# One of three elementwise products of a small attention moved from VectorE to GpSimd

**Trace summary.** One profiled execution on the slowest core, in us unless ns is written; L12 is line 12 of the kernel. 1 busy time (PEld: TensorE's weight loads), 2 busy tenths in 40 slices (PEclk: granted clock), 3 DMA queues, 4 the chain that ended last, 5 costly groups with the idle time before them and its releaser, 6 DMA issues. The chain is left out here.

```text
span 1266.8 us, 14538 instructions
## 1 busy us (share of the span) xinstructions
PE 998.2 (79%) x5438; PEld 726.1 (57%) x5438; DVE 465.0 (37%) x959; ACT 330.2 (26%) x644; POOL 206.8 (16%) x180
## 2 busy tenths in 40 slices
PE   3679899597878888898949999379889975188970
PEld 2467778445446565354438888365544564177860
DVE  3565642213575555336932323131450242011101
ACT  1244445202434545213201111012113121022210
POOL 4870001000000000001243544300000000500014
PEclk9779999766898999986969999776899955589995
DMA  7000000002000000011564662140000001547732
GB/s 188 10 9 8 1 1 1 13 1 68 1 1 1 2 1 1 1 29 55 200 244 147 229 201 67 17 110 1 1 1 0 1 1 57 155 135 215 208 110 63
DMA packets 39996, 80.71 MB, mean 64 GB/s; under 512 B 9633, under 2 KB 28649, under 8 KB 37789
## 3 DMA queue, kind: packets, MB, share of 16 engines
q1 hardware_dynamic: 30317, 71.43, 17.9%
q0 software_dynamic: 9616, 8.44, 3.4%
HBM read 68.75 MB, written 11.05 MB: 63 GB/s over the span
## 5 line engine op out<-in xcount | busy, mean ns | idle before, releaser
L1369 DVE TENSOR_REDUCE a_negm<-ps 111x1 f32<-111x333 f32 x144 | 66.5, 498 | 15.2 <-PE ps L1298 14.3
L1286 PE MATMUL ps<-a_parts,a_stack 96*96 96x333 bf16 x288 | 59.0, 334 | 13.2 <-PEq L121 9.7
L2251 PE MATMUL ps<-bk_xt,bk_w 96*128 96x128 f32 x432 | 57.6, 295 | 11.7 <-DMA bk_b<-in_e_b 10.6
L2251 PEld LDWEIGHTS ps<-bk_xt,bk_w 96*128 96x128 f32 x432 | 54.6, 207 | 16.1 <-issue 7.6
L1353 ACT ACTIVATE a_p<-ps 111x666 int32<-111x666 f32 x72 | 51.1, 726 | 42.4 <-PE ps L1312 40.4
L1656 PE MATMUL ps<-ex_xa,ex_w 128*128 128x167 f32 x384 | 60.4, 315 | 2.1 <-DVE ex_hidden L1726 1.5
L1656 PEld LDWEIGHTS ps<-ex_xa,ex_w 128*128 128x128 f32 x384 | 57.4, 196 | 4.5 <-DVE ex_xb L1719 2.4
L1709 ACT ACTIVATE ex_silu<-ps 128x501 f32<-128x501 f32 x32 | 18.9, 590 | 148.4 <-PE ps L1664 148.4
L2293 ACT ACTIVATE bk_hidden<-ps,bk_w 128x128 f32<-128x128 f32 x108 | 31.8, 366 | 82.5 <-PE ps L2251 82.4
L1286 PEld LDWEIGHTS ps<-a_parts,a_stack 96*96 96x96 bf16 x288 | 35.8, 134 | 28.1 <-issue 11.4
L1726 DVE TENSOR_TENSOR ex_hidden<-ex_silu,ps 128x501 f32<-128x501 f32 x32 | 21.6, 677 | 71.2 <-ACT ex_silu L1709 69.8
(11 more groups left out here) (321 smaller groups left out, 1998.5 us busy)
## 6 DMA issues: line engine op xcount, KB each, us to landing
ex_w<-in_e_gu SPq DMA_DIRECT2D x16, 1152.0 KB, 10.4
bk_w<-in_e_w SPq DMA_DIRECT2D x18, 579.0 KB
bk_w<-in_e_w SPq DMA_DIRECT2D x18, 576.0 KB
ex_w<-in_e_d SPq DMA_DIRECT2D x16, 576.0 KB, 7.9
txt_w<-in_txt_w SPq DMA_DIRECT2D x4, 576.0 KB
y_rows<-pk_zr SPq DMA_DIRECT2D x2, 999.0 KB
ar_y<-y_rows SPq DMA_DIRECT2D x6, 288.0 KB, 4.9
slot_x<-rt_zeros SPq DMA_DIRECT2D x1, 1728.0 KB, 6.3
```

Source lines behind the costliest of these rows:

```text
L1286: last = nc.tensor.matmul(ps[0:STACK, index[u] % FRONT_BANKS, 0:SEQ], w["stack"][:, i, o:o + STACK], parts[:, i, k, c, fcols], start=k == ...
L1369: nc.vector.tensor_reduce(negm[:, t, 4 * ch + j:4 * ch + j + 1], ps[0:RT, index[u] % FRONT_BANKS, 0:SEQ], AX.X, ALU.max, negate=True).then ...
L2251: last = nc.tensor.matmul(ps[:, BANKS * u + f // 3, (f % 3) * SLOTB:(f % 3 + 1) * SLOTB], w1[:, u, c * FF + f * 128:c * FF + (f + 1) * 128 ...
```

**Old kernel.**

- median of 3 runs: 1270.26 us (1266.59 to 1270.86)
- profiled execution: its own time, its span: 1268.71 us, 1266.8 us
- busy: TensorE, VectorE, ScalarE, GpSimd: 998.2, 465.0, 330.2, 206.8 us
- score products, L873: 18, 14.0 us
- value products, L895: 18, 12.6 us
- patch gathers on GpSimd, L287: 42, 43.5 us, mean 1035 ns
- granted TensorE clock, mean: 0.846

**Reference program.**

```python
x = word_emb[tri] + pos_emb3[None] + type_emb[0][None, None]
x = _ln(x, emb_ln_g, emb_ln_b)
for i in range(L):                                   # L = 2, H = 192, NH = 12, dh = 16
    q = (x @ Wq[i] + bq[i]).reshape(-1, 3, NH, dh)   # k, v alike
    scores = jnp.einsum('nqhd,nkhd->nhqk', q, k) * scale + bias
    a = jax.nn.softmax(scores, -1)
    c = jnp.einsum('nhqk,nkhd->nqhd', a, v).reshape(-1, 3, H)
    x = _ln(x + c @ Wo[i] + bo[i], ln1_g[i], ln1_b[i])
    f = jax.nn.gelu(x @ W1[i] + b1[i], approximate=False)
    x = _ln(x + f @ W2[i] + b2[i], ln2_g[i], ln2_b[i])
```

**Patch.** Of each step's three score products VectorE makes the first two and GpSimd the third; of the three value products likewise. GpSimd starts the score product once the step's q, k and v are copied and the previous step's context is reduced, and the value product when VectorE signals that the weights are normalised. VectorE waits for GpSimd's product before each of the two reduces. The 42 patch gathers no longer stand in one row: five follow each score product and two each value product.

```diff
@@ gpsimd
-                    patches.gather(pool, Patches.GATHERS)
+                    for i in range(GL):
+                        g = i % WTILES
+                        pool.wait_ge(s_cp, 3 * (i + 1))
+                        if i:
+                            pool.wait_ge(s_cx, i)
+                        pool.tensor_tensor(v.prod[:, 2, :, :], bc(v.qkv[:, g, 2, 0:D], 3, 1), v.qkv[:, g, :, D:2 * D],
+                                           ALU.mult).then_inc(s_pl, 1)
+                        patches.gather(pool, 7 * i + 5)
+                        pool.wait_ge(s_norm, i + 1)
+                        pool.tensor_tensor(v.prod[:, 2, :, :].rearrange("p k (h d) -> p k h d", d=DH),
+                                           bc(v.sc[:, 2, :, :], DH, 3),
+                                           v.qkv[:, g, :, 2 * D:3 * D].rearrange("p k (h d) -> p k h d", d=DH),
+                                           ALU.mult).then_inc(s_pl, 1)
+                        patches.gather(pool, 7 * (i + 1))
@@ vector, scores(i)
-                        for q in range(3):
+                        for q in range(2):
                             ins = nc.vector.tensor_tensor(v.prod[:, q, :, :], bc(v.qkv[:, g, q, 0:D], 3, 1),
                                                           v.qkv[:, g, :, D:2 * D], ALU.mult)
                         link(ins)
+                        dve.wait_ge(s_pl, 2 * i + 1)
                         s = v.sc[:, :, :, :]
                         link(nc.vector.tensor_reduce(s.rearrange("p q k h -> p (q k h)"),
@@ vector, values(i)
-                        link(nc.vector.tensor_tensor(s, s, bc(v.red[:, :, :], 3, 2), ALU.mult))
-                        for q in range(3):
+                        nc.vector.tensor_tensor(s, s, bc(v.red[:, :, :], 3, 2), ALU.mult).then_inc(s_norm, 1)
+                        dve.wait_ge(s_norm, i + 1)
+                        for q in range(2):
                             ins = nc.vector.tensor_tensor(
                                 v.prod[:, q, :, :].rearrange("p k (h d) -> p k h d", d=DH), bc(s[:, q, :, :], DH, 3),
                                 v.qkv[:, g, :, 2 * D:3 * D].rearrange("p k (h d) -> p k h d", d=DH), ALU.mult)
                         link(ins)
+                        dve.wait_ge(s_pl, 2 * i + 2)
                         nc.vector.tensor_reduce(v.cx[:, :, :], v.prod[:, :, :, :].rearrange("p q k f -> p q f k"),
                                                 AX.X, ALU.add).then_inc(s_cx, 1)
```

More of the change, by code:

```diff
@@ L540, in text_stage @@
                      "scores", "exps", "ctx", "turn1", "cols", "proj", "var1", "std1", "norm1", "turn2", "x1", "up",
-                     "gelu", "down", "var2", "std2", "norm2", "turn3", "x2", "gate", "sig", "gated", "sum", "var3",
+                     "gelu", "pool", "weights", "down", "var2", "std2", "norm2", "turn3", "x2", "gate", "sig", "gated", "sum", "var3",
                      "std3", "norm3", "turn4", "done",
@@ L546, in text_stage @@
                 s_sc, s_e, s_cx, s_t1, s_cols, s_proj, s_var1, s_std1, s_n1, s_t2, s_x1, s_up,
-                s_gelu, s_down, s_var2, s_std2, s_n2, s_t3, s_x2, s_gate, s_sig, s_gx, s_sum, s_var3,
+                s_gelu, s_pl, s_norm, s_down, s_var2, s_std2, s_n2, s_t3, s_x2, s_gate, s_sig, s_gx, s_sum, s_var3,
                 s_std3, s_n3, s_t4, s_done):
```

**Estimate beforehand.** In the text stage's serial loop TensorE waits on VectorE's value products, so these lie on the path. 5.1 us more, less 0.7 us in step 1, gave +4.4 us; with late signals 1275.0 us, 8 in 10 between 1269.0 and 1280.5.

**After the run.** The kernel now needs 0.57% more time.

The changed kernel takes 1278.09 us in the median of 20 executions (1264.41 to 1287.3), the kernel before 1267.8 us beside it; the ratio is 1.0057, with a 95% interval from 1.0034 to 1.0080, or about 7 us more. The ratio compares fast executions only; the medians of all executions, which still hold two slow ones of the changed kernel, are 10.3 us apart. The profiled execution spans 1279.7 us, 12.9 us more than that of before.

What follows compares the result with a forecast made beforehand.

Steps and rivals of the forecast that it cites:

- the two engines as strictly serial: Text stage, value products: VectorE's two, then GpSimd's one, with no overlap; 0.85 us more on the path per step.
- The rows that the prediction took for serial work: Profile before the change: score scaling 2.64 us, normally 0.56; patch gather 2.83 us, mean 1.035; read as engines not overlapping.
- first term: Value products of the text stage's six steps: 0.85 us more on the path each time, 5.1 us.
- the sum of 4.4 us: Whole kernel: value products' 5.1 us more, step 1 giving back 0.7 us; late signals add a little.
- The score products lie off the path: Text stage: score products end before VectorE's next wait, 1.98 us idle, so mostly cost nothing.
- the 0.7 us forecast: Text step 1: the score product lies on the path, GpSimd's share is ready early, giving back 0.7 us.
- about 4 us was forecast: Text step 0: GpSimd comes free only when its sum ends, at 40.74 us, so scores come about 4 us later.
- ScalarE's later exponential: Text step 0: its later start should about hide the scores' delay of about 4 us.
- the gathers in pieces: Text stage: patch gathers fit into the waits; five at about 1.25 us each just fit step 0.

**Why the prediction had the direction, and a wrong account of it.**

**The cause.** The changed kernel is 0.57% slower (ratio 1.0057, 1.0034 to 1.0080), about 7 us. Between 1.1 and 2.4 us of it are the work itself; the rest comes with a lower granted clock of TensorE. Shown by a kernel that touched neither GpSimd nor the gathers: with one extra 0.27 us multiply on VectorE in each value step of the kernel before, which lengthened TensorE's wait from 2.31 to 2.61 us as the change does, the time rose by 0.65% (0.32 to 0.97%), where six times 0.3 us is 0.14%, and the mean granted clock went from 0.844 to 0.839. The changed kernel's mean is 0.839 too.

**The direct cost by two ways.** With the clock at 2.4 GHz through the later steps, a step took 27.46 us after and 27.16 us before, 0.30 us more; six of these less 0.67 us that step 1 gives back make 1.1 us, or 2.4 us where step 0 costs 1.25 us as well (below). That leaves about 5 to 6 us for the clock. The second way is weaker: a straight line through the time and clock of 35 executions of before and 20 of after, taken in different sessions, gives 1272.7 and 1273.8 us at a mean clock of 0.842, with about 11 us for each 0.01 of clock, so that at the same clock the kernels are 1.1 us apart. Reckoned in the same way, the extra multiply on VectorE costs 3.4 us, where its count is 1.8 us, and unread work put on TensorE in each step costs 0.6 us, where its count is 5.4 us.

**The step that failed: the two engines as strictly serial.** The prediction took the value products as 1.4 us on VectorE, then 1.4 us on GpSimd, and 0.15 us of signals, 0.85 us more than before in each of six steps. Measured, the pair took 2.40 us instead of 2.10 us, 0.30 us more. GpSimd's product did last 1.40 us alone, as estimated, and 1.74 us beside VectorE's; VectorE's first took 0.76 us and its second 1.72 us. They hinder each other, yet some 0.4 us of the 2.8 us overlap, VectorE's second product ended last and not GpSimd's, and no time for signals showed: the reduce began 0.03 us behind it. The rows that the prediction took for serial work held other pairs, a scaling of the scores beside GpSimd's sum and a patch gather beside VectorE's products. The Trainium skill, "SBUF — State Buffer", section "Who interferes with whom", says that a VectorE instruction with two inputs in SBUF contends with a GpSimd instruction that reads SBUF; the 1.72 us against 0.76 us agrees.

**The term that was missing: the clock.** The prediction counted only work. In the profiled execution the steps from 102 to 192 us took 29.1 to 30.7 us instead of 27.2 us, with a mean granted clock of 0.66 in the 10 us behind each of the last three waits for the context, where before it was 1.00 behind two of the same three. The turning of the context took 1.28 us there, not 0.74 us, TensorE running at 1.2 GHz instead of 2.4 GHz. The Trainium skill, "TensorE: Matmul & The Clock Gate", section "What's actually happening", has the lower rate as the default state, which activity releases; the fall to 0.66 behind a wait agrees. An oversized first term (5.1 us for 1.8 us) and a missing one of about 5 to 6 us brought the sum of 4.4 us near the measured 7 us. That is luck, and the total says little for the account.

**What held, wholly or in part.** The score products lie off the path in the later steps: VectorE and GpSimd together took 2.64 us instead of 2.10 us there, and only VectorE's idle time before the next statistics fell, from 1.98 to 1.45 us. In step 1, where GpSimd's score product is ready early, the reduce began 1.45 us after VectorE's first product instead of 2.12 us, the 0.7 us forecast. In step 0 the scores were ready 4.7 us later, where about 4 us was forecast, but ScalarE's later exponential did not quite hide it: it began only 0.17 us later because that execution was about 1 us ahead, and ScalarE idled 1.25 us for the scores. Of six profiled executions with GpSimd's score product two show this 1.25 us, and four hide the delay wholly. No cost of the gathers in pieces is shown, and none is excluded within this interval: with the value product back on VectorE, and the score product and the gathers as changed, the whole kernel took 0.22% more than before (-0.07 to 0.52%, or at most 6.6 us).

**What stays open.** Why a longer step lowers the clock. The length of the wait does not decide it: with 0.73 us of unread work on TensorE behind the wait, which stayed 2.31 us, the kernel took 1.04% more (0.55 to 1.52%) at a clock of 0.838 instead of 0.847, where the work itself is worth about 5.4 us, 0.43%; with the value product back the clock of the profiled execution fell behind 2.31 us as well; and in one execution of the changed text stage it stayed up behind 2.61 us. Of the last three steps in profiled executions, four of nine with the long wait and four of twelve with the short one and no added work ran at a granted clock of 1.00 for the 25 us behind the wait, too few to tell them apart. Eight unread products on TensorE ahead of each wait held all nine, but brought the whole changed kernel only from 0.57 to 0.31% over before, and 5.4 us in the median over the kernel before with the same products. In a profiled pair of these two 7.4 of the 8.3 us lay behind the text stage: from the image branch to the attention TensorE was busy 88.3 us instead of 81.2 us with the same instructions, at a granted clock of 0.67 instead of 0.72. So how much of the clock's loss lies in the text stage is not settled, and neither is what lowers the clock behind it. Cut behind the image branch, the changed kernel was 4.3 us slower in the median of six, with overlapping ranges, and its quickest execution (298.05 us) was under every one of before (299.78 us and more).

**What to carry to other kernels.**

Where TensorE waits for a vector engine in a loop and its granted clock already falls in some executions, count a small delay not only by its own length but also by the clock it can cost: here 0.3 us a step was 1.8 us of work, and about 5 to 6 us came with the clock. Record the clock of many executions beside their times, and read the direct cost from steps at full clock; a comparison at equal mean clock is a rough check, which gave 0.6 us for 5.4 us of added work. Moving one of three products to GpSimd is no gain where both engines multiply from SBUF at the same moment; it did pay in step 1, where GpSimd's product was done before VectorE began.

**What the runs showed of the hardware.**

The same wait let the clock fall in some executions and not in others: executions of one kernel spread over 1.5 to 2%, along with a mean clock from about 0.83 to 0.85. A step that costs 27.46 us at the full clock costs 29.1 to 30.8 us where it falls. The stretch from the image branch to the attention, the same instructions in all kernels, took 99.4 us at a granted clock of 0.72, 103.4 to 104.9 us at 0.69 and 106.9 to 107.8 us at 0.67. A VectorE product of 576 columns beside a GpSimd product takes 0.76 us when it is first and 1.72 us when it is second, while GpSimd's goes from 1.40 to 1.74 us.
